# Attention units of a two-layer vision tower with the scores first and the values last

## The chip, the cores and the metric

One core of one Trainium2 chip runs the whole program in one launch. The metric is the device time in microseconds; the kernel before was timed three times, and each kernel also has one execution taken with the hardware profiler.

## The reference

The input is 32 images of 3 x 96 x 96. A patch embedding gives 37 tokens of width 256 per image. Two layers follow, each of attention (16 heads of 64) and a feed-forward part, with a layer norm ahead of each.

```python
h = tok(x)                                        # 32 x 37 x 256
h = h + attn0(layernorm(h))                       # causal softmax, @ wo.T
h = h + ffn0(layernorm(h))                        # piecewise-linear gelu, 256 -> 1024 -> 256
h = h + attn1(layernorm(h))                       # softmax, @ Wo + bo
h = h + moe(layernorm(h))                         # 8 experts, all computed, gates cut at a rank
# attention: softmax(q k^T / 8) v for each head, heads joined, then the out projection
```

## The kernel before, in words

All activations lie transposed, feature by token. Three images make a group of 111 tokens (the last group has two, 74 tokens); eleven groups make four chunks (`CHUNKS`: 336 columns each, the last 186). A mask cuts the scores between images of a group. Each fp32 product with weights is split into high and low parts (`split_products`, L572 to L583, the products on L578): high by high, high by low, low by high.

Attention goes through 22 units (`UNITS`): chunk by chunk, half of the heads (0 to 7, 8 to 15) by half, group by group. A unit is thus one group and eight heads. Units 0, 3, 6, 9, 12, 15, 18 and 20 open a half (`half_begins`). Steps of one unit and who does them:

- `scores(u)` on TensorE (L713, L719): eight products into two PSUM banks S0 and S1, on top of a mask product. It waits for the exponentials of the unit before, which read these banks, and where a half opens also for the copies of its query and key rows (`qk_act`).
- `row_max` on VectorE (L1304), `exps` on ScalarE (L1007), eight each reading a bank quarter, `invert_sums` on VectorE (L1312), `normalise` on GpSimd (L557).
- `transposes(2u)` and `transposes(2u + 1)` on TensorE (L730), both through the one bank T0, each copied out by `move_t` on VectorE (L1319). They are done one unit later, in unit u + 1. The second of a pair waits for the copy of the first.
- `values(u)` on TensorE (L744), in unit u + 1 as well, into bank O0, then `high_out` on ScalarE (L1018) and `low_out` on VectorE (L1328).

Into the units TensorE's other work is dealt out: `project_v(u)` (copied by `move_v`, L1298); eight query and key blocks per half for the next half (`qk_blocks`: 2, 3 and 3 blocks in the three units of a half, 4 and 4 in the fourth chunk, none in the last half), each copied out by ScalarE's `move_q` (L997); in units 7, 13, 19 and 23 the out projection of a finished chunk (`project_out`, two halves of 24 products, `out_due`), added by `add_out` (L1337, L1339). A layer norm of another chunk starts in units 0, 6, 9, 12, 15 and 20: `mean` on TensorE (L623) in the unit where it is due, `center` on VectorE and `square` on ScalarE there too, `add_squares` and `variance` (L636) one unit later, `inv_root`, `newton` (L1195 to L1197) and `apply` (L1205 to L1207) two units later. `add_halves` (L1181) runs one unit ahead of its mean. Value, out and block products rotate through three PSUM banks, D0, D1 and O1 (`BJ`), in a fixed order (`job_names`); each waits for the copy of the third job before.

The order on every engine is written out by hand: each engine has one in-order queue, and an instruction waits on semaphores ahead of it. On VectorE the end of a unit is: `add_out(due, 0)`, `center`, `add_squares`, `newton`, `low_out`, `add_out(due, 1)`, `apply`, `add_halves`, in unit 4 `prepare` or `prepare_gates` (L1262 to L1288), in units 1 and 2 of layer 2 and the last four of both layers quarters of later weights (`low_quarter`, L1139). The last two units of queries and keys have none to fill the time, so `keep_busy` (L674) issues products whose result nobody reads.

Of the kernel before, what the change touches and what calls it, by code (L numbers as in the profile page):

```python
# [46 lines left out]
NUNIT = len(UNITS)  # L47
# [36 lines left out]
def vit_tower(nc, x, w_lin, weights, small, ident_in, mask_in, b1_in, out):  # L84
    with ExitStack() as ctx:
# [337 lines left out]
        def place_in_half(u):  # L423

            c, half, g = UNITS[u]
            return GROUPS[c].index(g), len(GROUPS[c])

        def half_begins(u):

            return u < NUNIT and place_in_half(u)[0] == 0  # L430

        def qk_blocks(u):


# [12 lines left out]
        def ln_due(l, u):  # L447


            if not 0 <= u < NUNIT:  # L450
                return None
            c, half, g = UNITS[u]
            n, chunk = 2 * l + half, c - 1 if half else c + 1
            return (n, chunk) if place_in_half(u)[0] == 0 and 0 <= chunk < NC else None
# [130 lines left out]
        def _(pe):  # L585
# [77 lines left out]
            def attention(l, n):  # L663
# [97 lines left out]
                    project_qk(i)  # L761
                for u in range(NUNIT + 2):
                    blocks, due = qk_blocks(u), out_due(u)
                    if half_begins(u):
                        if u == 0:
                            project_v(u)
                        else:
                            transposes(2 * u - 2)
                        scores(u)
                    else:  # L770
                        if u < NUNIT:
                            scores(u)
                        if 0 <= u - 1 < NUNIT:
                            transposes(2 * u - 2)
                    if 0 < u < NUNIT:
                        project_v(u)
                    if ln_due(l, u):
                        mean(*ln_due(l, u))
                    ahead = ("v", u + 1) if u + 1 < NUNIT else ("out", KD * (NC - 1))
                    if u == NUNIT:  # L780
                        keep_busy(*ahead, 6)
                    if 0 <= u - 1 < NUNIT:
                        transposes(2 * u - 1)
                    if u == NUNIT + 1:
                        keep_busy(*ahead, 5)
                    elif u > 0 and due is None and not blocks:
                        keep_busy(*ahead, 4)
                    if due is not None:
                        project_out(due, 0)
                    else:  # L790
                        for i in blocks[:1]:
                            project_qk(i)
                    if 0 <= u - 1 < NUNIT:
                        values(u - 1)
                    if l == 1 and u == NUNIT + 1:
                        router(0)
                    if due is not None:
                        project_out(due, 1)
                    if l == 1 and u == NUNIT + 1:
                        router(1)  # L800
                        mean(3, 3)
                        router(2)
                    for i in blocks[0 if due is not None else 1:]:
                        project_qk(i)
                    if ln_due(l, u - 1):
                        variance(*ln_due(l, u - 1))

            pe.wait_ge(w_low, 1)
            pe.wait_ge(x0_low, 1)
# [142 lines left out]
        def _(act):  # L952
# [40 lines left out]
            def attention(l):  # L993
                def move_q(i):
                    w, row = CHUNKS[i // 16][1], qk_row(i)
                    act.wait_ge(qk_mm[l], i + 1)
                    nc.scalar.activation(work[:, row, 0:w], job_bank("qk", i)[:, 0:w], ACT.Copy,  # L997
                                         scale=DH ** -0.5 if row < KO else 1.0).then_inc(qk_act[l], 1)

                def exps(q):  # L1000
                    nt = NTOK[UNITS[q // 2][2]]
                    act.wait_ge(s_max[l], q + 1)
                    if q >= 4:
                        act.wait_ge(t_mm[l], q - 3)
                    for i in range(QH):
                        k = QH * (q % 4) + i
                        nc.scalar.activation(probs[0:nt, q % 4, i * GW:i * GW + nt],  # L1007
                                             BS[q % 2][0:nt, i * GW:i * GW + nt], ACT.Exp,
                                             bias=negmax[0:nt, k:k + 1],
                                             accum_out=sums[0:nt, k:k + 1]).then_inc(s_exp[l], 1)  # L1010

                def high_out(u):
                    c, half, g = UNITS[u]
                    nt, a = NTOK[g], g * GW - CHUNKS[c][0]
                    act.wait_ge(o_mm[l], u + 1)
                    if c >= 2:
                        act.wait_ge(out_mm[l], KD * (c - 1))
                    nc.scalar.activation(heads_out(0, c, half, a, nt), out_pair(nt),  # L1018
                                         ACT.Copy).then_inc(o_high[l], 1)

                for i in range(8):
                    move_q(i)
                high_part(FIRST_W + W_QKVO[l] + 3)
                for u in range(NUNIT + 1):
                    blocks, due = qk_blocks(u), out_due(u)
                    if ln_due(l, u - 2):
                        inv_root(*ln_due(l, u - 2))
                    if u < NUNIT:
                        exps(2 * u)
                        exps(2 * u + 1)  # L1030
                    n = 0 if due is not None else 1
                    for i in blocks[:n]:
                        move_q(i)
                    if u >= 1:
                        high_out(u - 1)
                    for i in blocks[n:]:
                        move_q(i)
                    if ln_due(l, u):
                        square(*ln_due(l, u))
                    if u in (NUNIT - 3, NUNIT - 2):  # L1040
                        high_part(tail_weight(l)[u - (NUNIT - 3)])
# [76 lines left out]
        def _(dve):  # L1118
# [173 lines left out]
            def attention(l):  # L1292
# [56 lines left out]
                add_halves(*ln_due(l, 0))  # L1349
                for u in range(NUNIT + 2):  # L1350
                    due = out_due(u)
                    if half_begins(u):
                        if u > 0:
                            move_t(2 * u - 2)
                        row_max(2 * u)
                    else:
                        if u < NUNIT:
                            row_max(2 * u)
                        if 0 <= u - 1 < NUNIT:
                            move_t(2 * u - 2)  # L1360
                    if u < NUNIT:
                        row_max(2 * u + 1)
                    if u < NUNIT:
                        invert_sums(2 * u)
                    if 0 <= u - 1 < NUNIT:
                        move_t(2 * u - 1)
                    if u < NUNIT:
                        move_v(u)
                        invert_sums(2 * u + 1)
                    if due is not None:  # L1370
                        add_out(due, 0)
                    if ln_due(l, u):
                        center(*ln_due(l, u))
                    if ln_due(l, u - 1) and ln_due(l, u - 1) not in LN_WHOLE:
                        add_squares(*ln_due(l, u - 1))
                    if ln_due(l, u - 2):
                        root = newton(*ln_due(l, u - 2))
                    if 0 <= u - 1 < NUNIT:
                        low_out(u - 1)
                    if l == 1 and u == NUNIT + 1:  # L1380
                        move_logits(0)
                    if due is not None:
                        add_out(due, 1)
                    if ln_due(l, u - 2):
                        apply(*ln_due(l, u - 2), root)
                    if ln_due(l, u + 1):
                        add_halves(*ln_due(l, u + 1))
                    if u == 4:
                        (prepare, prepare_gates)[l]()
                    if l == 1 and u in (1, 2):  # L1390
                        for k in (2 * u - 2, 2 * u - 1):
                            low_quarter(FIRST_W + 9, k)
                    if u >= NUNIT - 2 and (l, u) != (1, NUNIT + 1):
                        k = 2 * (u - (NUNIT - 2))
                        for k in (k, k + 1):
                            low_quarter(tail_weight(l)[k // SPLITS], k % SPLITS)
# [174 lines left out]
            for s in range(E * NC * KH):  # L1571
                n, m = s // KH, s % KH
# [93 lines left out]
```

## Time and profile before

| | |
|---|---|
| median of three runs | 986.09 us (984.7 to 990.92) |
| profiled execution, whole | 987.36 us |
| its span, first to last instruction | 985.6 us |
| TensorE busy with matmuls | 937.1 us, 95% |
| TensorE busy with weight loads | 866.7 us, 88% |
| VectorE, ScalarE, GpSimd busy | 579.6, 541.5, 154.8 us |
| mean granted TensorE clock | 0.993 |

The attention of layer 1 lies from 42 to 232 us, that of layer 2 from 328 to 520 us; the experts take what follows. PE is TensorE's matmuls, PEld its weight loads, which run beside them. As matmuls overlap, their busy share says little about spare time; a pause is read better from the weight loads, where idle time in brackets stands with what ended it.

### The profile page before, as it was taken

What the parts mean: (1) busy time and instruction counts of PE and PEld (TensorE: products, weight loads), DVE (VectorE), ACT (ScalarE), POOL (GpSimd) and SP (SyncE); (2) the same over time, 40 slices, a digit from 0 to 9 for tenths busy, and PEclk for the clock granted to TensorE, in tenths of its full rate; (3) what the DMA queues carried; (4) which work ended last, traced back from release to release, by engine and by line L of the source; (5) the groups of instructions that cost most, each with busy time, mean ns of one, the idle gap of its engine ahead of it and who ended that gap; (6) DMA issues with size and microseconds to landing.
All of it is one profiled execution on the core that took longest, in us unless ns stands there. A gap on an engine that the chain in (4) does not pass through costs nothing.

```text
span 985.6 us, 18614 instructions
## 1 busy us (share of the span) xinstructions
PE 937.1 (95%) x7135; PEld 866.7 (88%) x7135; DVE 579.6 (59%) x1251; ACT 541.5 (55%) x1569; POOL 154.8 (16%) x173
## 2 busy tenths in 40 slices
PE   6999999999699999999999899999999999999998
PEld 5888889788577878888789898999999999999998
DVE  5566575746998574666556677565353545544342
ACT  4666464653764654655554535556564657555452
POOL 0332121220000121222110000341110111110111
PEclk9999999999999999999899899999999999999999
DMA  8310000002000210000002021101011111100001
GB/s 323 129 44 2 1 1 1 2 1 86 1 1 4 83 44 1 2 2 1 2 1 86 1 86 44 44 6 69 13 44 44 44 44 44 44 1 1 1 14 38
DMA packets 8796, 34.46 MB, mean 35 GB/s; under 512 B 642, under 2 KB 5122, under 8 KB 5380
## 3 DMA queue, kind: packets, MB, share of 16 engines
q1 hardware_dynamic: 8708, 33.28, 9.5%
q8 instruction: 56, 0.92, 0.4%
q14 instruction: 32, 0.26, 0.1%
HBM read 32.06 MB, written 1.22 MB: 34 GB/s over the span
## 4 chain that ended last, share of the span: by engine, by line
issue 32%; PE 21%; DVE 6%; POOL 5%; ACT 3%; POOLq 0%; DVEq 0%; ACTq 0%
PE O L578 7%; PE D L578 7%; POOL h L362 4%; PE O L744 2%; PE T L730 2%; PE S L719 1%; ACT probs L1007 1%; DVE hid L1544 1%; DVE wslot L1139 1%; DVE probsT L1319 1%; ACT hid L1111 1%; POOL h L374 1%; PE S L713 1%; ACT work L1107 1%; PE O L865 1%
## 5 line engine op out<-in xcount | busy, mean ns | idle before, releaser
L1544 DVE TENSOR_TENSOR hid<-work,hid 128x300 fp32r<-128x300 f32 (+1 forms) x256 | 138.9, 564 | 192.0 <-ACT hid L1111 191.8
L578 PE MATMUL O<-hid,wslot 128*128 128x300 f32 (+3 forms) x1680 | 242.3, 302 | 0.0
L578 PEld LDWEIGHTS O<-hid,wslot 128*128 128x128 f32 x1680 | 234.6, 190 | 0.6
L578 PE MATMUL D<-xn,wslot 128*128 128x300 f32 (+3 forms) x1368 | 223.6, 308 | 1.4 <-ACT hid L1111 1.4
L578 PEld LDWEIGHTS D<-xn,wslot 128*128 128x128 f32 x1368 | 198.8, 190 | 6.1 <-ACT hid L1111 2.7
L1107 ACT ACTIVATE work<-D,prm 128x300 f32<-128x300 f32 (+1 forms) x128 | 66.7, 521 | 181.9 <-PE D L578 181.7
L1007 ACT ACTIVATE probs<-S,negmax 111x111 f32<-111x111 f32 (+1 forms) x352 | 117.5, 358 | 59.3 <-DVE negmax L1304 59.1
L557 POOL TENSOR_TENSOR probs<-probs,rsum 111x444 f32<-111x444 f32 (+1 forms) x88 | 80.9, 920 | 385.1 <-DVE rsum L1312 385.1
L578 PE MATMUL S<-xn,wslot 128*128 128x300 f32 (+3 forms) x864 | 134.4, 302 | 0.0
L578 PEld LDWEIGHTS S<-xn,wslot 128*128 128x128 f32 x864 | 123.7, 189 | 0.3
L362 POOL TENSOR_TENSOR h<-h,work 128x300 f32<-128x300 f32 (+1 forms) x56 | 49.5, 905 | 287.6 <-DVE work L1563 287.6
L1304 DVE TENSOR_REDUCE negmax<-S 111x4 f32<-111x444 f32 (+1 forms) x88 | 51.4, 599 | 60.8 <-PE S L719 60.6
L1007 ACT ACTIVATION_READ_ACCUMULATOR probs<-S,negmax 111x1 f32 (+1 forms) x352 | 75.7, 215 | 0.0
L1107 ACT ACTIVATE work<-S,prm 128x300 f32<-128x300 f32 (+1 forms) x128 | 68.2, 533 | 5.4 <-PE S L578 3.1
L1111 ACT ACTIVATE hid<-S,prm 128x300 fp32r<-128x300 f32 (+1 forms) x128 | 68.1, 532 | 0.0
L997 ACT ACTIVATE work<-D 128x336 f32<-128x336 f32 (+1 forms) x84 | 35.9, 431 | 58.5 <-PE D L578 58.4
L1111 ACT ACTIVATE hid<-D,prm 128x300 fp32r<-128x300 f32 (+1 forms) x128 | 66.4, 518 | 0.0
L1319 DVE COPY probsT<-T 111x444 f32<-111x444 f32 (+1 forms) x88 | 53.0, 602 | 10.7 <-PE T L730 9.3
L1139 DVE TENSOR_TENSOR wslot<-raw,wslot 128x512 fp32r<-128x512 f32 x84 | 58.1, 707 | 0.1
L730 PEld LDWEIGHTS T<-ident,probs 111*111 111x111 f32 (+1 forms) x352 | 43.4, 172 | 14.7 <-issue 6.9
L730 PE MATMUL T<-ident,probs 111*111 111x111 f32 (+1 forms) x352 | 50.8, 267 | 3.5 <-DVE probsT L1319 3.3
L578 PE MATMUL D<-wslot,xn 128*111 128x512 f32 (+1 forms) x192 | 52.5, 409 | 0.0
(174 smaller groups left out, 1166.7 us busy)
## 6 DMA issues: line engine op xcount, KB each, us to landing
raw<-in_moe SPq DMA_DIRECT2D x16, 1024.0 KB, 4.8
raw<-in_attn SPq DMA_DIRECT2D x7, 1024.0 KB, 4.8
work<-in_x SPq DMA_DIRECT2D x2, 1008.0 KB, 8.2
w2f<-in_attn SPq DMA_DIRECT2D x1, 1024.0 KB, 12.5
raw<-in_ffn SPq DMA_DIRECT2D x1, 1024.0 KB, 5.0
w2f<-in_ffn SPq DMA_DIRECT2D x1, 1024.0 KB, 4.7
raw<-in_x SPq DMA_DIRECT2D x2, 504.0 KB, 5.3
out<-h SPq DMA_DIRECT2D x3, 300.0 KB, 2.9
```

Of the source, the lines that this page charges most:

```text
L362: nc.gpsimd.tensor_tensor(h[:, dc, a:a + w], h[:, dc, a:a + w], moe_y(j)[:, 0:w], ALU.add).then_inc(h_moe, 1)
L557: nc.gpsimd.tensor_tensor(pr, pr, rb, ALU.mult).then_inc(p_norm[l], 1)
L578: mm = pe.matmul(psum, a, b, start=(first and k == 0), stop=(k == 3 * n - 1))
L730: mm = pe.transpose(BT[0][0:nt, i * GW:i * GW + nt], probs[0:nt, q % 4, i * GW:i * GW + nt], ident[0:nt, 0:nt])
L997: nc.scalar.activation(work[:, row, 0:w], job_bank("qk", i)[:, 0:w], ACT.Copy, scale=DH ** -0.5 if row < KO else 1.0).then_inc(qk_act[l], 1)
L1007: nc.scalar.activation(probs[0:nt, q % 4, i * GW:i * GW + nt], BS[q % 2][0:nt, i * GW:i * GW + nt], ACT.Exp, bias=negmax[0:nt, k:k + 1], a ...
L1107: nc.scalar.activation(moe_g(s)[:, 0:w], BH[s % 4][:, 0:w], ACT.Gelu_apprx_tanh, bias=bias).then_inc(m_gelu, 1)
L1111: nc.scalar.activation(moe_hid(s, 0), BH[s % 4][:, 0:w], ACT.Gelu_apprx_tanh, bias=bias).then_inc(m_high, 1)
L1139: nc.vector.tensor_tensor(low[:, sl], piece_raw(i)[:, sl], high.bitcast(F32)[:, sl], ALU.subtract).then_inc(dve_split if k == SPLITS - 1 e ...
L1304: nc.vector.tensor_reduce(negmax[0:nt, k:k + QH], BS[q % 2][0:nt, 0:QH * GW].rearrange("p (h n) -> p h n", h=QH)[:, :, 0:nt], AX_X, ALU.ma ...
L1319: nc.vector.tensor_copy(probsT[0:nt, q % 2, :].rearrange("p (h n) -> p h n", h=QH)[:, :, 0:nt], BT[0][0:nt, 0:QH * GW].rearrange("p (h n) ...
L1544: nc.vector.tensor_tensor(moe_hid(s, 1), moe_g(s)[:, 0:w], moe_hid(s, 0).bitcast(F32), ALU.subtract).then_inc(m_hid, 1)
```

## The change

In every unit the scores come first, also where a half opens (there the first transposes, and in unit 0 the value projection, had come ahead of them). Between the second transposes and the values now stand both halves of an out projection that is due, all query and key blocks, and the variance; before, one half or one block stood there, and the rest came after the values. ScalarE moves all blocks ahead of `high_out`, and VectorE does `row_max(2u)` ahead of `move_t(2u - 2)` everywhere and `low_out` behind the second `add_out`. No operation is added or taken away. With the deletion of `half_begins` the line numbers behind it shift.

```diff
@@ TensorE
                 for u in range(NUNIT + 2):
                     blocks, due = qk_blocks(u), out_due(u)
-                    if half_begins(u):
-                        if u == 0:
-                            project_v(u)
-                        else:
-                            transposes(2 * u - 2)
+                    if u < NUNIT:
                         scores(u)
-                    else:
-                        if u < NUNIT:
-                            scores(u)
-                        if 0 <= u - 1 < NUNIT:
-                            transposes(2 * u - 2)
-                    if 0 < u < NUNIT:
+                    if 0 <= u - 1 < NUNIT:
+                        transposes(2 * u - 2)
+                    if u < NUNIT:
                         project_v(u)
...
                     if due is not None:
                         project_out(due, 0)
-                    else:
-                        for i in blocks[:1]:
-                            project_qk(i)
-                    if 0 <= u - 1 < NUNIT:
-                        values(u - 1)
-                    if l == 1 and u == NUNIT + 1:
-                        router(0)
-                    if due is not None:
+                        if l == 1 and u == NUNIT + 1:
+                            router(0)
                         project_out(due, 1)
-                    if l == 1 and u == NUNIT + 1:
-                        router(1)
-                        mean(3, 3)
-                        router(2)
-                    for i in blocks[0 if due is not None else 1:]:
+                        if l == 1 and u == NUNIT + 1:
+                            router(1)
+                            mean(3, 3)
+                            router(2)
+                    for i in blocks:
                         project_qk(i)
                     if ln_due(l, u - 1):
                         variance(*ln_due(l, u - 1))
+                    if 0 <= u - 1 < NUNIT:
+                        values(u - 1)
@@ ScalarE
-                    n = 0 if due is not None else 1
-                    for i in blocks[:n]:
+                    for i in blocks:
                         move_q(i)
                     if u >= 1:
                         high_out(u - 1)
-                    for i in blocks[n:]:
-                        move_q(i)
@@ VectorE
-                    if half_begins(u):
-                        if u > 0:
-                            move_t(2 * u - 2)
+                    if u < NUNIT:
                         row_max(2 * u)
-                    else:
-                        if u < NUNIT:
-                            row_max(2 * u)
-                        if 0 <= u - 1 < NUNIT:
-                            move_t(2 * u - 2)
+                    if 0 <= u - 1 < NUNIT:
+                        move_t(2 * u - 2)
...
-                    if 0 <= u - 1 < NUNIT:
-                        low_out(u - 1)
                     if l == 1 and u == NUNIT + 1:
                         move_logits(0)
                     if due is not None:
                         add_out(due, 1)
+                    if 0 <= u - 1 < NUNIT:
+                        low_out(u - 1)
```

## Rows read from the trace of the kernel before

**Rows 1.** Waits of the whole run: total us, times, longest us.
```profile
PEld O L744 <- DVE probsT L1319: 15.5, 34, 1.5
PEld S L713 <- ACT probs L1007: 2.4, 2, 1.2
```
**Rows 2.** Waits of TensorE's weight loads, 44 to 218 us (layer 1).
```profile
PEld T L730 <- issue: 1.5, 2, 0.8
```
**Rows 3.** Waits of TensorE's weight loads, 330 to 506 us (layer 2).
```profile
PEld T L730 <- issue: 1.8, 2, 1.1
```
**Rows 4.** Timeline, weight loads of unit 4, layer 1: start us, length us, then the group.
```profile
72.21 0.13 PEld L713 LDWEIGHTS S<-maskb,masku 40*111 40x111 bf16 x2 [0.21 <-issue]
...
73.32 0.47 PEld L730 LDWEIGHTS T<-ident,probs 111*111 111x111 f32 x4
73.70 1.22 PEld L578 LDWEIGHTS D<-wslot,xn 128*111 128x111 f32 x6
...
74.98 0.60 PEld L730 LDWEIGHTS T<-ident,probs 111*111 111x111 f32 x4
75.50 0.92 PEld L578 LDWEIGHTS O<-xn,wslot 128*128 128x128 f32 x6
76.63 0.77 PEld L744 LDWEIGHTS O<-probsT,vbuf 111*64 111x64 f32 x16 [0.21 <-DVE probsT L1319]
77.54 1.84 PEld L578 LDWEIGHTS D<-xn,wslot 128*128 128x128 f32 x12
79.59 0.13 PEld L713 LDWEIGHTS S<-maskb,masku 40*111 40x111 bf16 x2 [0.21 <-issue]
```
**Rows 5.** Timeline, weight loads, unit 20 (values, then scores of unit 21).
```profile
220.39 0.58 PEld L744 LDWEIGHTS O<-probsT,vbuf 74*64 74x64 f32 x16
221.05 0.11 PEld L713 LDWEIGHTS S<-maskb,masku 40*74 40x74 bf16 x2
```
**Rows 6.** Timeline, weight loads at the opening of unit 6, mean included.
```profile
87.41 0.52 PEld L730 LDWEIGHTS T<-ident,probs 111*111 111x111 f32 x4
88.27 0.13 PEld L713 LDWEIGHTS S<-maskb,masku 40*111 40x111 bf16 x2 [0.33 <-ACT work L997]
...
89.37 1.21 PEld L578 LDWEIGHTS D<-wslot,xn 128*111 128x111 f32 x6
90.64 0.42 PEld L623 LDWEIGHTS T<-sq,mean_w 128*128 128x128 f32 x2
```
**Rows 7.** Timeline of unit 4: first row maxima, copies of the values' result.
```profile
73.44 0.62 DVE L1304 TENSOR_REDUCE negmax<-S 111x4 f32<-111x444 f32 x1 [1.04 <-PE S L719]
...
77.66 0.54 ACT L1018 ACTIVATE hid<-O 128x444 fp32r<-128x444 f32 x1 [0.44 <-PE O L744]
...
78.23 0.62 DVE L1328 TENSOR_TENSOR hid<-O,hid 128x444 fp32r<-128x444 f32 x1 [1.13 <-ACT hid L1018]
```
**Rows 8.** Timeline, `prepare` in unit 4 and what follows it in unit 5.
```profile
78.77 0.32 DVE L1262 CAST pick<-ident 8x8 fp32r<-8x8 f32 x2
...
81.80 0.62 DVE L1304 TENSOR_REDUCE negmax<-S 111x4 f32<-111x444 f32 x1
...
83.06 0.46 PEld L730 LDWEIGHTS T<-ident,probs 111*111 111x111 f32 x4 [0.78 <-issue]
```
**Rows 9.** Timeline of VectorE, `apply` (first of three) and `add_halves`, unit 8.
```profile
117.47 0.85 DVE L1205 TENSOR_TENSOR xc<-xc,rs 128x672 f32<-128x672 f32 x1
...
119.67 0.50 DVE L1181 TENSOR_TENSOR sq<-h 128x336 f32<-128x336 f32 x1
```
**Rows 10.** Timeline of VectorE, layer 2: two quarters of weights; the gates' preparation.
```profile
350.91 1.29 DVE L1139 TENSOR_TENSOR wslot<-raw,wslot 128x512 fp32r<-128x512 f32 x2
...
364.39 1.08 DVE L1280 MEMSET gateT<- 128x1232 f32 x1 [0.21 <-issue]
```
**Rows 11.** The page's costliest groups: busy us, mean ns, idle before.
```profile
L1007 ACT ACTIVATE probs<-S,negmax 111x111 f32<-111x111 f32 (+1 forms) x352 | 117.5, 358 | 59.3 <-DVE negmax L1304 59.1
```
**Rows 12.** Window 484 to 492 us: PE, PEld, DVE, ACT, POOL busy; granted clock; DMA.
```profile
484.00:492.00 8.00, 8.00 (x50) 6.93 (x49) 2.15 (x5) 3.69 (x20) 1.12 (x2) 0.57 0.01 2
```

More of the change, by code:

```diff
@@ L426, in place_in_half @@
             return GROUPS[c].index(g), len(GROUPS[c])
-        def half_begins(u):
-            return u < NUNIT and place_in_half(u)[0] == 0
         def qk_blocks(u):
```

## The prediction, before the result was known

> **What bounds the kernel now.** I read the busy times first, then who waits for whom, then TensorE's weight loads in order of time, because in both attention stages TensorE hardly ever rests and its weight loads show the exact place of every pause. All waits of its weight loads on transposed probabilities come to 15.5 us in 34 places, the waits of the scores on the exponentials to 2.4 us [rows 1], the pauses ahead of the transposes in the inner units to 1.5 and 1.8 us in two places of either layer [rows 2, 3]. So the change can only win in gaps of under 1.6 us each, and lose by new ones. What sets the rhythm of a unit is TensorE's own list; the other engines have slack of some tenths only at two points: the transposes need VectorE's copy of the ones before, and the values need its copy of the second ones.
>
> A plain unit of the first layer [rows 4]: scores 72.21, first transposes 73.32, value projection 73.70, second transposes 74.98, block 75.50, values 76.63, two blocks 77.54, next scores 79.59; 7.38 us in all. What the reader should see there is the idle time in brackets: 0.21 us ahead of values and again ahead of the scores, though nothing is late. It stands where a product 128 rows deep and wide is followed by narrow ones. There is none between blocks.
>
> **What the change takes away.**
> Plain units. Order becomes blocks, values, scores. The 0.21 us ahead of the values stays, the one ahead of the scores (0.20 beyond two blocks) goes, if scores follow values as closely as in the one place where they do already: 0.66 us from start to start for 0.58 of loads, so 0.08 after them [rows 5], where a block came 0.14 after (76.63, 0.77 long, 77.54). Gain 0.20 + 0.06 = 0.26 us. Of the 19 units with blocks and values per layer 12 are of this kind: 24 x 0.26 = 6.2 us.
>
> Units that open a half (3, 6, 9, 12, 15, 18, 20). Before: transposes 87.41, scores 88.27 after a wait of 0.33 for ScalarE's copy of the last key block, value projection 89.37: 1.96 us [rows 6]. After: scores and transposes as in a plain unit, 1.11 + 0.38 = 1.49 [rows 4]. The values now cover that copy. Gain 0.47 + 0.06 = 0.53 each, no gap ahead of the scores being there to win: 14 x 0.53 = 7.4 us.
>
> Waits of values. With two or three blocks between the second transposes and the values, the copy is always there. 15.5 us less 34 x 0.21 of switching that stays is 8.4; the last units have no blocks and keep about 0.6 of it: 7.8 us [rows 1].
>
> Unit 0. Scores go ahead of the value projection, so the exponentials start about a projection earlier and the 1.2 us wait of unit 1's scores goes in both layers [rows 1]. But the scores of unit 0 now wait for the last key block's copy, which the projection had covered. I take 1.9 of the 2.4 us.
>
> Gains: 6.2 + 7.4 + 7.8 + 1.9 = 23.3 us.
>
> **What it adds.** The wait that moves is VectorE's. `low_out` needs ScalarE's `high_out`, which needs the values; these now end the unit. Behind `low_out` in VectorE's queue stand the norm's `apply`, the sum of halves, `prepare`, quarters of weights, and then the next unit's row maxima and the copy of its first transposes, for which the second transposes wait. Start of the values to `high_out` is 1.03 us (76.63 to 77.66), then 0.57 to `low_out`, 0.54 more to what is behind it (78.23 to 78.77) [rows 4, 7, 8]. As the scores come 0.85 after the values, VectorE is free 1.29 us after the scores start; in a plain unit the row maxima begin 1.23 after anyway (72.21 to 73.44) [rows 7]. So a plain unit pays nothing, its cover being that ScalarE and VectorE do both copies while the scores run.
>
> With X us of work behind `low_out`, the row maxima start at 1.29 + X. The second transposes started 1.26 us after them where they were late (81.80 to 83.06) [rows 8] and are due at 2.77 (74.98 - 72.21) [rows 4]. The stall is X + 1.29 + 1.26 - 2.77 = X - 0.22; with a mean of 0.5 us ahead of the transposes (90.64, 0.42 long) [rows 6] it is X - 0.72.
> X: `apply` 2.20 (117.47 to 119.67), sum of halves 0.42 (0.50 long, a little under the next) [rows 9]; `prepare` 3.03 (78.77 to 81.80) [rows 8]; two quarters 1.2, the gates' preparation about 1.9 with its small operations [rows 10].
> - Unit 3, after `apply` in unit 2: 2.0. Layer 2 has two quarters there as well: 3.2.
> - Units 9 and 12, `apply` and halves, mean ahead: 1.9 each, both layers. Unit 15, whose norm is 186 of 336 columns wide: about 1.1. Unit 18: 2.0.
> - Unit 5: 2.8 in layer 1 (`prepare`), 1.7 in layer 2. Unit 2 of layer 2: 1.0 (quarters).
> Layer 1: 2.0 + 2.8 + 3.8 + 1.1 + 2.0 = 11.7. Layer 2: 1.0 + 3.2 + 1.7 + 3.8 + 1.1 + 2.0 = 12.8. Less what these very units wait now, 1.5 + 1.8 [rows 2, 3]: 21.2 us. In unit 18 four narrow blocks follow, and the third needs the bank of the late value copy: 0.3 more per layer, 21.8 us. Bounds: a stall isn't paid twice, since eight exponentials of 0.358 us [rows 11], 2.9 us, fit between the late row maxima and the values, which come 3.8 us after them (1.26, then 0.52, two blocks of 0.9 and 0.23); with that cover gone, each of the thirteen would cost up to 1 us again, 35 us. Below, if half of what VectorE does behind `low_out` found slack, 10 us.
>
> Moved without price: both halves of the out projections and the variance, of the same length in either place; ScalarE's moves of all blocks ahead of `high_out`, each waiting for nothing later than before; `add_out` ahead of `low_out`, its product being ready. The SP and POOL queues are not passed by anything, and no DMA moves.
>
> Sum at full clock: 21.8 - 23.3 = -1.5 us.
>
> **The clock.** In layer 2 the granted clock was 0.57 from 484 to 492 us [rows 12], the lower level of 1.2 GHz for most of it, right behind a values stall as long as the longest in [rows 1]; the twin stretch of layer 1 stayed up after the same pauses. That cost 8 x 0.43 = 3.4 us. By the list above the changed kernel has thirteen pauses of 1.0 to 3.2 us, ten of them 1.7 or more. From one fall fewer to nine more are possible; three units now have a pause of 0.8 to 1.1 and one of about 1.5 behind it [rows 1 to 3] and one of them fell; after the change two are as long together (2.8 and 3.2) and eight a little shorter. I take one fall more: +3.4, in all +1.9 us.
> The Trainium skill (TensorE: Matmul & The Clock Gate, Why this matters for your kernels) says that idle gaps between bursts of matmuls send the clock back. The trace agrees in this one place.
>
> Profiled execution before 987.36 us, span 985.6: 989.3 for its like after. The median of the runs shown, 986.09, is 1.3 lower, so I predict **988 us**.
>
> **Rivals.**
> - *Forecast*, gains and stalls of like size, zero to three more falls: 984 to 995. Chance 0.80.
> - *The clock falls at most of the long stalls* (eight of the ten of 1.7 us and over, where I count two falls): 988 + 6 x 3.4 = 1008; it is over 1% slower from three more falls beyond mine. For it, the one fall [rows 12]; against it, the same pauses without a fall. Chance 0.08.
> - *The gaps at a change of kind aren't a matter of order.* Then plain and opening units give back 13.6 us: 1001, slower. Against it, blocks in a row show none and values to scores only 0.08 [rows 4, 5]. Chance 0.05. The Trainium skill (Perfetto Trace Analysis, Optimization Strategy) would read one gap that repeats as a sign of too few buffers, which no order cures; here 0.21 us stand even where the operands are long ready, so the trace is against that reading.
> - *VectorE is not late*: the copies behind `low_out` fit in slack that I missed, and only the gains show: 986 - 23 = 963, faster. The order of VectorE's queue speaks against it. Half of it gives 975. Chance 0.07 together.
>
> Faster by over 1% (under 976) 0.07, slower by over 1% (over 996) 0.13, within 1% 0.80; 1% is about what a measurement of this kernel can tell from no change. Range **980 to 998**: it holds the forecast with its falls and either sum 6 us off, and leaves out the other three cases, 0.2.
>
> **What would show it.** Right: waits of values almost gone outside the last units; no pause ahead of scores in opening units; new pauses of 2 to 3 us ahead of the second transposes (or the mean) in units 3, 5, 9, 12, 18; plain units of 7.1 us instead of 7.4. Wrong: plain units no shorter, other pauses than these, or the granted clock under 0.9 in more than two stretches of the attention stages.

## The result and the profile after

The changed kernel took 995.22 us (median of four runs, 989.9 to 1000.27), the kernel before beside it 985.39. The ratio is 1.0102, 95% interval 1.0068 to 1.0135: slower by one per cent, inside the stated range and 7 us above the predicted 988, but just over the 984 to 995 of my forecast and just over the 1% within which I had put it with a chance of 0.80. Its profiled execution took 989.9 us, span 988.1, at a granted clock of 0.995. The other three had 0.990, 0.988 and 0.982. So the profile shows the best case of this kernel; a repeat (below) shows a usual one.

A plain unit of the profile after (unit 2, layer 1), weight loads in order of time: start us, length us, group.

```profile
57.39 0.13 PEld L709 LDWEIGHTS S<-maskb,masku 40*111 40x111 bf16 x2
...
58.50 0.46 PEld L726 LDWEIGHTS T<-ident,probs 111*111 111x111 f32 x4
58.88 1.20 PEld L574 LDWEIGHTS D<-wslot,xn 128*111 128x111 f32 x6
60.14 0.60 PEld L726 LDWEIGHTS T<-ident,probs 111*111 111x111 f32 x4
60.67 0.92 PEld L574 LDWEIGHTS D<-xn,wslot 128*128 128x128 f32 x6
...
63.65 0.77 PEld L740 LDWEIGHTS O<-probsT,vbuf 111*64 111x64 f32 x16 [0.21 <-issue]
64.56 0.13 PEld L709 LDWEIGHTS S<-maskb,masku 40*111 40x111 bf16 x2
```

Three blocks now lie between the second transposes and the values, the pause ahead of the scores is gone, and the unit takes 7.17 us where [rows 4] had 7.38. The 0.21 us ahead of the values stayed, though the last copy they need had ended 2.07 us before them (VectorE, 60.96, 0.62 long). From the values to the scores it is 0.91 us, as it was from the values to a block, not 0.85.

The price is in what follows this very unit. TensorE and VectorE at the opening of unit 3:

```profile
66.05 1.20 PEld L574 LDWEIGHTS D<-wslot,xn 128*111 128x111 f32 x6
69.25 0.47 PEld L726 LDWEIGHTS T<-ident,probs 111*111 111x111 f32 x4 [1.99 <-issue]
...
65.25 0.62 DVE L1310 TENSOR_TENSOR hid<-O,hid 128x444 fp32r<-128x444 f32 x1 [1.07 <-ACT hid L1003]
65.79 0.85 DVE L1187 TENSOR_TENSOR xc<-xc,rs 128x672 f32<-128x672 f32 x1
...
68.00 0.61 DVE L1286 TENSOR_REDUCE negmax<-S 111x4 f32<-111x444 f32 x1
68.53 0.61 DVE L1301 COPY probsT<-T 111x444 f32<-111x444 f32 x1
```

Read it from below: the second transposes (69.25) wait for the copy at 68.53, this stands behind the row maxima at 68.00, these behind `apply` (65.79 on), and that behind `low_out`, which idled 1.07 us for the values of the unit that had just ended. The row maxima start 3.44 us behind the scores of 64.56, where [rows 7] had 1.23. TensorE pauses for 1.99 us.

The waits of the attention steps' weight loads from 42 to 520 us, which holds both attention stages and the feed-forward part between them (total us, times, longest):

```profile
PEld T L726 <- issue: 23.3, 18, 3.2
PEld O L740 <- issue: 9.2, 32, 0.5
PEld T L619 <- DVE sq L1163: 5.9, 6, 1.3
...
PEld T L632 <- DVE sq L1169: 3.4, 2, 1.7
```

The waits of the values are down from 15.5 us to the 9.2 of switching, and those of the transposes are up to 23.3. The mean (L619) now waits for `add_halves`, which it did nowhere before, and the waits of the variance (L632) for `add_squares` have grown from 0.6 us in two places to 3.4. The last is one that I had not foreseen. In the last units there is no block to cover anything:

```profile
225.88 0.97 PEld L670 LDWEIGHTS O<-mean_w 128*128 128x128 f32 x8
228.56 0.30 PEld L632 LDWEIGHTS T<-sq,mean_w 128*128 128x128 f32 x2 [1.71 <-DVE sq L1169]
229.32 0.77 PEld L740 LDWEIGHTS O<-probsT,vbuf 111*64 111x64 f32 x16 [0.47 <-issue]
230.23 0.28 PEld L726 LDWEIGHTS T<-ident,probs 74*74 74x74 f32 x4
...
233.23 0.28 PEld L726 LDWEIGHTS T<-ident,probs 74*74 74x74 f32 x4 [1.35 <-issue]
```

The variance of unit 21 now stands ahead of the values and holds them up for 1.71 us. VectorE, after a late `low_out`, copies the next transposes late as well, and the last ones wait another 1.35.

### The profile page after: what moved, and what is told of

It is laid out like the page before. It is cut to its first block, busy times and chain, and to the rows that moved or that the text cites. A ratio compares the mean times of both kernels' runs of the same rounds, so it can differ in the third digit from the quotient of the medians.

```text
span 988.1 us, 18614 instructions
## 1 busy us (share of the span) xinstructions
PE 928.7 (94%) x7135; PEld 861.9 (87%) x7135; DVE 577.6 (58%) x1251; ACT 540.4 (55%) x1569; POOL 154.8 (16%) x173
## 4 chain that ended last, share of the span: by engine, by line
issue 32%; PE 23%; DVE 6%; POOL 5%; ACT 2%; POOLq 0%; DVEq 0%; ACTq 0%
PE D L574 7%; PE O L574 7%; POOL h L362 4%; PE O L740 2%; PE T L726 2%; PE S L715 1%; DVE wslot L1121 1%; DVE hid L1521 1%; PE S L574 1%; ACT hid L1093 1%; POOL h L374 1%; PE O L850 1%; POOL vbuf L372 1%; ACT work L1089 0%; PE S L709 0%
## 5 line engine op out<-in xcount | busy, mean ns | idle before, releaser
L574 PE MATMUL O<-hid,wslot 128*128 128x300 f32 (+3 forms) x1680 | 239.8, 300 | 0.0
L574 PE MATMUL D<-xn,wslot 128*128 128x300 f32 (+3 forms) x1368 | 220.1, 306 | 1.9 <-ACT hid L1093 1.4
L1310 DVE TENSOR_TENSOR hid<-O,hid 128x444 fp32r<-128x444 f32 (+1 forms) x44 | 26.7, 606 | 85.7 <-ACT hid L1003 85.5
L726 PEld LDWEIGHTS T<-ident,probs 111*111 111x111 f32 (+1 forms) x352 | 41.9, 172 | 33.7 <-issue 24.7
```

Of the source, the lines that this page charges most:

```text
L574: mm = pe.matmul(psum, a, b, start=(first and k == 0), stop=(k == 3 * n - 1))
L726: mm = pe.transpose(BT[0][0:nt, i * GW:i * GW + nt], probs[0:nt, q % 4, i * GW:i * GW + nt], ident[0:nt, 0:nt])
```

## Experiments

My theory (A): VectorE's queue behind `low_out` makes the pauses, and the granted clock falls behind the long ones. The rivals were that the excess was chance or that the clock's falls have another cause (B, C), and that the gain of a better version has nothing to do with the changed order (D).

**The changed kernel again.** No edit.

> The changed kernel as it is, timed again beside the kernel before. The profiled execution of it is only 2.5 us longer in span (988.1 to 985.6) at a clock of 0.995, its other executions 2 to 10 us more at 0.990 to 0.982. Theory A (pauses of VectorE's making plus more falls of the clock): +4 to +7 us at equal clock and the rest from falls, so 990 to 1000 with the clock 0.003 to 0.010 under that of before, ratio 1.005 to 1.013. Rival B (the +10 us of the first measurement were chance): ratio within 1.003.

Measured: 996.29 us (992.26 to 999.93, seven runs), before 985.45, ratio 1.0099 (1.0065 to 1.0133). Granted clock 0.982 to 0.994, that of before 0.988 to 0.998. The pauses of its profiled execution (0.991) and the windows around them: window, its length, busy us of PE, PEld, DVE, ACT, POOL, then granted clock, share of DMA and GB/s.

```profile
85.69 0.47 PEld L726 LDWEIGHTS T<-ident,probs 111*111 111x111 f32 x4 [2.82 <-issue]
359.92 0.82 PEld L726 LDWEIGHTS T<-ident,probs 111*111 111x111 f32 x4 [3.18 <-issue]
490.40 0.46 PEld L726 LDWEIGHTS T<-ident,probs 111*111 111x111 f32 x4 [2.00 <-issue]
```
```profile
86.00:90.00 4.00, 4.00 (x19) 4.00 (x18) 1.58 (x5) 2.70 (x14) 1.85 (x2) 0.57 0.00 0
358.00:367.00 9.00, 7.05 (x48) 6.43 (x50) 4.11 (x10) 4.24 (x19) 1.85 (x2) 0.62 0.33 118
492.00:500.00 8.00, 7.75 (x57) 6.83 (x56) 2.25 (x5) 3.09 (x15) 1.39 (x2) 0.57 0.01 3
```

Each window lies at or right behind one of the long pauses: unit 5 of layer 1, units 3 and 18 of layer 2. By the clock alone 4 x 0.43 + 9 x 0.38 + 8 x 0.43 = 8.6 us are missing there; against the version without falls (below) the two attention stages are 7.5 us longer. B is out: the interval of the ratio lies above the 1.003 that it allowed.

**Variance behind the values in the last units.**

```diff
+                    if u > NUNIT - 2 and 0 <= u - 1 < NUNIT:
+                        values(u - 1)
                     if ln_due(l, u - 1):
                         variance(*ln_due(l, u - 1))
-                    if 0 <= u - 1 < NUNIT:
+                    if u <= NUNIT - 2 and 0 <= u - 1 < NUNIT:
                         values(u - 1)
```

> The changed kernel, but in the last three units, which have no blocks, the variance stands behind the values as before. Theory A: the wait of 1.7 us ahead of the variance and most of the 1.35 us ahead of the last transposes go in either layer: attention stages 1.5 to 2.2 us shorter each, 3 to 4.5 us in all against the changed kernel at equal clock; about 986 to 996. Rival (the late norm only shifts the wait to another engine): under 1 us.

Measured: 990.65 us (984.83 to 994.43), ratio 1.0046 (1.0017 to 1.0074), 5.6 us under the changed kernel; its clock ran from 0.985 to 0.998, and its profiled execution (0.987) has falls of its own, so this time doesn't size the edit; the pair of versions below does. The waits are back to 0.31 ahead of the variance and 0.55 ahead of the last transposes.

**`low_out` one unit later.** Before, VectorE did it at the end of the unit in which the values run; now it does it in the next one, behind the second row maxima, for the values of units 0 to 18.

```diff
+                    if 2 <= u < NUNIT - 1:
+                        low_out(u - 2)
...
-                    if 0 <= u - 1 < NUNIT:
+                    if NUNIT <= u + 2 and 0 <= u - 1 < NUNIT:
                         low_out(u - 1)
```

> The changed kernel, but VectorE does low_out of a unit (up to the 18th) one unit later, behind the second row maxima, where it waits for the exponentials anyway; apply, sum of halves, prepare and quarters no longer wait for the values. Theory A: the row maxima start at 1.9 (after apply) or 2.3 us (apply and halves) behind the scores instead of 3.5 to 4.7, the pauses ahead of the second transposes fall from 25 us to under 5 in all, and with them the falls of the clock: 965 to 975 us, 20 to 30 under the changed kernel. Rival (VectorE's queue is not what makes them late): no more than 3 us.

Measured: 973.12 us (971.77 to 974.25), ratio 0.9864 (0.9829 to 0.9899), 23 us under the changed kernel. The waits of the transposes fell from 24.7 us (to the end of layer 2's stage, 42 to 525 us) to 10.4, of which 4.8 stand in the last two units, those of the mean from 5.9 us to nothing, and the clock stayed at 1.00 through both attention stages of the profiled execution. A holds, and the rival is out. The longest pause left is 1.64 us, in unit 3 of layer 2, where two quarters of weights and `apply` still stand ahead of the row maxima.

**Both edits.**

> Both edits together. Theory A: 962 to 972 us, 1.5 to 2.5% under the kernel before. Rival: the two gains don't add, since the clock's falls come with either; then as the better of the two.

Measured: 968.46 us (967.61 to 969.17), ratio 0.9817 (0.979 to 0.9845). That is 4.7 us under the version before it, at a clock that is a little higher (0.996 to 1.000 for 0.994 to 0.998). In the profiled executions neither has a fall in the attention stages, and there the last out projections come 3.7 us sooner in all (see the table in the next section): this is what the variance's place is worth. The place of `low_out` (L1312) at the opening of unit 3, from the repeat of this kernel:

```profile
66.41 0.61 DVE L1288 TENSOR_REDUCE negmax<-S 111x4 f32<-111x444 f32 x1
66.94 0.61 DVE L1303 COPY probsT<-T 111x444 f32<-111x444 f32 x1
67.47 0.61 DVE L1288 TENSOR_REDUCE negmax<-S 111x4 f32<-111x444 f32 x1
67.99 0.61 DVE L1312 TENSOR_TENSOR hid<-O,hid 128x444 fp32r<-128x444 f32 x1
68.54 0.18 DVE L1296 RECIPROCAL rsum<-sums 111x4 f32<-111x4 f32 x1
```
```profile
67.67 0.46 PEld L726 LDWEIGHTS T<-ident,probs 111*111 111x111 f32 x4 [0.44 <-issue]
```

It lies where VectorE would wait for the exponentials anyway, and the pause is 0.44 us instead of 1.99.

**Unread products in the pauses** of the changed kernel, first too many, then half as many. `FILL` holds how many for each layer and unit; nothing else is changed.

```diff
+                    if (l, u) in FILL:
+                        keep_busy("qk", blocks[0], FILL[l, u][0])
                     if ln_due(l, u):
                         mean(*ln_due(l, u))
+                    if (l, u) in FILL and FILL[l, u][1]:
+                        keep_busy("qk", blocks[0], FILL[l, u][1])
```

> The changed kernel with products that nobody reads issued into its thirteen new pauses (3 to 24 of about 0.12 us each, a little less than each pause holds). Theory A (the clock falls behind these pauses because TensorE idles in them): no falls of the granted clock at units 3, 5 and 18 any more, mean clock up from 0.990 to 0.996 or more, time 985 to 991, 5 to 10 us under the changed kernel's 996. Rival C (falls come from elsewhere): still 994 to 998 with the clock near 0.990.

Measured: 1006.0 us, ratio 1.0216 (1.018 to 1.0252). I had read the eight weight loads of four such products as eight products. Each takes 0.24 us, so the fill itself became the delay, up to 5.56 us at unit 3 of layer 2. The time can't tell A from C; no fall of the clock is in the attention stages of its profiled execution.

> The changed kernel with half as many unread products in its new pauses (1 to 12). In the version before, one such product turned out to take 0.24 us, two weight loads of 0.12, so that the filling was twice as long as the pauses. Theory A: now the filling fits (1.7 us in pauses of 2.0, 2.9 in 3.2), no fall of the clock in the attention stages, mean clock 0.996 or more; the attention costs what it costs at full clock: 985 to 989, 7 to 11 us under the changed kernel. Rival C (falls come from elsewhere than idleness): 994 to 998 with the clock near 0.990.

Measured: 989.94 us (988.52 to 992.77, twelve runs), ratio 1.0044 (1.0023 to 1.0066), clock 0.991 to 1.000, mostly 0.995 to 0.997. The attention stages of the profiled execution stay up:

```profile
42.00:230.00 188.00, 183.71 (x1635) 161.88 (x1633) 112.44 (x232) 107.20 (x449) 45.88 (x46) 1.00 0.04 13
320.00:525.00 205.00, 200.46 (x1769) 178.25 (x1768) 126.08 (x261) 111.81 (x459) 40.55 (x44) 1.00 0.06 22
```

The filling delays nothing: from the last two blocks ahead of the stage to its last out projection, layer 1 takes 195.64 us here and 195.62 in the first profile of the changed kernel, neither with a fall in that layer. The changed kernel was 10.8 us over the kernel before beside it, the filled one is 5.1 over it (989.94 against 984.86), each beside its own timing of the kernel before, so 5.8 us are gone with the same order on every engine. C is out: what the changed kernel loses to the clock it loses because TensorE idles in the pauses. (I had expected 985 to 989.)

**Scores first alone**, on the kernel before: scores ahead of the transposes in every unit, VectorE's row maxima ahead of its copy likewise, blocks and values where they were.

```diff
-                    if half_begins(u):
-                        ...
+                    if u < NUNIT:
+                        scores(u)
+                    if 0 <= u - 1 < NUNIT:
+                        transposes(2 * u - 2)
+                    if u < NUNIT:
+                        project_v(u)
```

> The kernel before with the scores first in every unit and nothing else changed: blocks still straddle the values. Theory A: where a half opens, the scores wait bare for the copy of the last key block, about 1.8 us from that block's start instead of 0.93 + 0.86 with the transposes between, and 0.4 us per opening is lost (5 us); 1 to 2 us come back at unit 0 and some of the value waits there shrink: 985 to 990. Rival: scores first is the part that wins by itself, 978 to 982.

Measured: 981.05 us, ratio 0.996 (0.9935 to 0.9984): a small gain. My expectation was wrong and its rival right. The bare wait of the scores came about as worked out (10.5 us for 4.3 in the kernel before), but the earlier row maxima took more off the waits of the values, from 15.5 us to 8.3:

```profile
PEld S L713 <- ACT work L990: 10.5, 14, 0.8
...
PEld O L744 <- DVE probsT L1312: 8.3, 34, 0.5
```

**Values last alone**: the changed kernel with the old opening of a half on TensorE (shown) and VectorE.

```diff
+                    if half_begins(u):
+                        if u == 0:
+                            project_v(u)
+                        else:
+                            transposes(2 * u - 2)
+                        scores(u)
...
```

> The changed kernel with the old opening of a half (first transposes, then scores; in unit 0 the value projection first): the values' new place alone. Theory A: the pauses behind apply shrink from 2.0 to about 1.2 us, as the first transposes' copy no longer stands behind the row maxima, the openings lose 0.27 us each: 987 to 995, 2 to 5 us under the changed kernel, with fewer falls of the clock at units 3 and 18 (that at unit 5 stays). Rival: both parts needed for any gain, over 996.

Measured: 995.05 us, ratio 1.0107 (1.0071 to 1.0143), just over the 987 to 995 that I expected and no better than the whole change. The pauses behind `apply` shrank (at unit 3 of layer 1 to 1.29 us), but new waits of the values and longer ones of a bank came with them:

```profile
PEld T L730 <- issue: 17.6, 18, 2.8
...
PEld O L744 <- DVE probsT L1312: 4.4, 8, 0.9
...
PEld D L578 <- DVE vbuf L1291: 3.0, 2, 1.5
```

Scores first alone is a little faster and values last alone as slow as both, so it is the values' place that makes the kernel slower.

**Deferred `low_out` on the old order.** The same edit on the kernel before.

> The kernel before with only VectorE's low_out deferred by a unit. Theory A: with the old order low_out seldom waits long, so this takes about 0.5 us off the late openings: 981 to 984. Rival D (the gain of the deferred version over the kernel before has nothing to do with the changed order): 968 to 974.

Measured: 980.72 us, ratio 0.9965 (0.9937 to 0.9994): 3 us, against 23 on the new order. D is out.

**GpSimd's split moved.** In layer 1 the first transposes done in unit 1 waited for a normalisation that stood behind a 4.58 us split of the out weights. Here, with both edits above, the split comes behind the fourth normalisation.

```diff
                     nc.gpsimd.tensor_tensor(pr, pr, rb, ALU.mult).then_inc(p_norm[l], 1)
+                    if l == 0 and q == 3:
+                        split(FIRST_W + W_FF - 1)
-            for i in range(NSTART, FIRST_W + W_FF):
+            for i in range(NSTART, FIRST_W + W_FF - 1):
                 split(i)
```

> The version with both edits (968.5 us), and GpSimd's split of the out weights in layer 1 moved from ahead of the first normalisation to behind the fourth. Theory A: the 1.15 us wait of unit 1's first transposes goes, and nothing waits for the out weights before unit 7: 1 us less, 967 to 968. Rival: the split of 4.6 us now delays the normalisations behind it, whose results unit 3's transposes need: the same or 1 to 2 us more.

> The version with both edits again, beside the one with the moved split: 968 to 969.5, so that a difference of 1 us can be told.

Measured: 966.74 us (ratio 0.9825, 0.9795 to 0.9855) beside 967.68 for both edits alone (0.9831, 0.9801 to 0.9861). The medians differ by 0.9 us with ranges that overlap, which proves nothing by itself; the profiles do. The 1.17 us wait of unit 1 is gone, and between the points of the table in the next section layer 1 takes 184.20 us for 185.28, layer 2, where nothing was moved, 185.39 for 185.40. This is the fastest version, 1.75% under the kernel before.

## Why the prediction was right, and where not

The time fell inside the range, and the mechanisms of the forecast are all there: shorter plain and opening units, new pauses of VectorE's making in the units named, and falls of the clock behind them. But the sum at full clock had the wrong sign, and two of the signs that I had named for being wrong did show: the variance waits where I had no pause, and the repeat has three stretches of lowered clock in the attention stages where I allowed two.

The table has the time from the start of the last two query and key blocks ahead of an attention stage to the start of its last out projection, in profiled executions (us).

| kernel | layer 1 | layer 2 | lowered clock at |
|---|---|---|---|
| before | 192.70 | 195.61 | 484 to 492 |
| changed, first profile | 195.62 | 196.87 | 356 to 362 |
| changed, repeat | 197.15 | 201.37 | 86 to 90, 358 to 367, 492 to 500 |
| changed, pauses filled | 195.64 | 195.43 | none |
| `low_out` deferred | 187.09 | 187.23 | none |
| both edits | 185.25 | 185.38 | none |

The fall of before cost 3.1 us: from the scores of unit 18 to those of unit 20 it is 23.62 us in layer 1 (192.31 to 215.93) and 26.74 in layer 2 (476.97 to 503.71). Without it both stages of before take 385.2 us, those of the filled version 391.1. So the changed order costs 5.9 us at full clock, where my sum had -1.5.

**Right: the stalls.** The rule that a stall is X less 0.22 us held to 0.04 us. Profiled, forecast in brackets: unit 3, 1.99 (2.0) and in layer 2 3.20 (3.2); unit 5, 2.83 (2.8) and 1.66 (1.7); unit 2 of layer 2, 0.99 (1.0); unit 18, 2.00 (2.0) and a bank wait of 0.41 (0.3). Where a mean stands ahead it held less well: units 9, 12 and 15 had two pauses instead of the one I summed, ahead of the mean and behind it, 1.29 + 0.82 and 1.14 + 0.82 us (1.9 each) and 0.52 + 0.82 (1.1). All stalls and bank waits come to 26.3 us where I had 25.1.

**Too large by 0.05: the gain per unit.** The step "0.66 for 0.58 of loads, so 0.08 after them" took its price from values and scores of the 74-token group. At 111 tokens scores follow values at the distance of a block. Plain units won 0.21 us, not 0.26; over 38 units that is 1.9 us.

**Failed: "moved without price: ... the variance".** I had checked its length, not its wait. Where blocks stand ahead of it, its operand is long ready; in unit 21 none do. From the second transposes of unit 21 to those of unit 22 it is 5.76 us before (224.30 to 230.06) and 7.74 after (225.49 to 233.23). Layer 2 has the same two lengths within 0.01. Price: 4.0 us for both layers together; the two deferred versions differ by 3.7.

**Failed: unit 0.** I took 1.9 us. From the last two blocks ahead of the stage to the scores of unit 1 layer 1 won 0.8 us and lost as much again at the next transposes, behind GpSimd's split. That engine's queue I had declared unaffected because no order on it changed; its work was all the same what came last:

```profile
50.75 0.47 PEld L726 LDWEIGHTS T<-ident,probs 111*111 111x111 f32 x4 [1.15 <-POOL probs L553]
```
```profile
45.23 4.58 POOL L544 TENSOR_TENSOR wslot<-raw,wslot 128x2048 fp32r<-128x2048 f32 x1 [2.17 <-ACT wslot L942]
49.78 1.80 POOL L553 TENSOR_TENSOR probs<-probs,rsum 111x444 f32<-111x444 f32 x2
```

Layer 2 won 0.3. Together 0.3 instead of 1.9.

With all of this the sum at full clock is -1.5 + 1.2 + 1.9 + 4.0 + 1.6 = +7.2 us, where the profiles show +5.9; 1.3 us of it I can't assign. My sum had the wrong sign because it was a small difference of two sums over 20 us, and all the misses fell on one side.

**The clock.** The mechanism was the right one, and its size in the median too small. Forecast: one fall more than before, 3.4 us. Against the filled version, whose attention stages stayed at 1.00, the repeat's are 7.5 us longer, with three windows of lowered clock; between the medians, each taken against the kernel before beside it, it is 5.8. Unlike the pauses, the falls aren't the same in every execution, so the single profile of before, with one fall in the attention stages, didn't show how often they come. Of the 10.8 us between the medians of before (985.45) and of the repeat (996.29), 5.1 are thus order and pauses (5.9 at full clock in the table; the median of before has falls of its own in it), where I had -1.5, and 5.8 are falls, where I had 3.4.

**Luck: the profiled execution.** I had put the like of before's profile at 989.3 us, and it came at 989.9. But for -1.5 us of order it had +5.9, and for +3.4 us of clock it had less than before: one fall of 1.4 us in the attention stages instead of one of 3.1, and behind these stages 1.9 us less, with the clock down from 552 to 556 us where before it was down from 548 to 556. The two misses nearly cancelled.

The Trainium skill (TensorE: Matmul & The Clock Gate, Why this matters for your kernels) ties the lower clock to idle gaps between bursts of matmuls. The pair of changed and filled kernel agrees: same order, pauses filled, no fall in the attention stages of the profiled execution.

**The rival of too few buffers** is out: the plain units did become shorter. The 0.21 us ahead of the values remained in units with three blocks of cover, so it belongs to the change of kind and not to a late operand. The reading of a repeated gap as a possible shortage of buffers (the Trainium skill, Perfetto Trace Analysis, Optimization Strategy) doesn't hold for this gap.

**The rival "VectorE is not late"** gave 963 for the gains alone. The version with both edits came near it, 967 to 968, but not as the rival had it: its attention stages are 14.6 us shorter than those of before at full clock (370.6 for 385.2), not 23, pauses of 4.9 us in all are still left ahead of the second transposes in units 3, 9 and 18, and the rest of the 17 to 18 us in the medians fits the falls of before that no longer come. That 963 was so near is in part luck.

## What to carry to other kernels

A step moved to the end of a stage drags along everything that stands behind its consumer in another engine's in-order queue; before moving it, write down for that queue how long the work behind is, and move the consumer into a place where its engine idles anyway. Here nearly the same order of TensorE is 1.0% slower or 1.7 to 1.8% faster than before, by the place of one 0.6 us operation on VectorE and one variance. A small difference of two large sums has no certain sign. Steps that are hidden in the common unit must be looked at in the units without cover, at either end of the loop.

## What was new about the hardware

Pauses of 2.0 to 3.2 us of TensorE, each in an otherwise full stretch, stood ahead of stretches at the lower level of 1.2 GHz (0.57 and 0.62 in the windows above) in some executions and not in others: in the first profiled execution the clock stayed at 1.00 behind the 2.83 us pause of unit 5, in the repeat it fell behind one of 2.82 us at the same place. Shorter ones stood ahead of a fall too: in the kernel before, unit 18 of layer 2 pauses for 0.73 and 1.54 us and the clock is down from 484 us on, while the same two pauses in layer 1 had no fall behind them. Filling the pauses of the changed kernel with products that nobody reads kept the clock up and won 5.8 us in the median. It cost nothing where the filling was shorter than the pause (195.64 us for 195.62 in layer 1); twice as much of it took the kernel from 5.1 to 22.4 us over the one before.
